# A decoder layer's beginning: three pairs projected into three banks, the second pair's scores in the turned probabilities' banks, cross-weight products inside the first batch

### Which function is being tuned?

```python
# B=8, S=256, D=128; self-attention H=16 heads of 64; context 512 rows; F=512; all float32
def attn(x, norm_scale, wq, wk, wv, w_out, b_out):
    h = rmsnorm(x, norm_scale)
    q, k, v = (einsum('bsd,dhe->bshe', h, w) for w in (wq, wk, wv))
    weights = softmax(einsum('bqhd,bkhd->bhqk', q * 64 ** -0.5, k))
    return einsum('bqhe,hed->bqd', einsum('bhqk,bkhd->bqhd', weights, v), w_out) + b_out

def xattn(ctx, q, Wk, Wv, bv, Wq, bq, Wo, bo):
    kp, vp, qp = ctx @ Wk, ctx @ Wv + bv, q @ Wq + bq
    return (softmax(qp @ kp.T / sqrt(128)) @ vp) @ Wo.T + bo

x = x + attn(layernorm(x), ...)
x = x + xattn(ctx, layernorm(x), ...)
x = x + quantised_ffn(layernorm(x), ...)      # uint8 activations, int8 weights, relu
```

### What was edited?

The beginning projects pairs 0, 1 and 2 into `q_bank`, `o_bank` and `acc_bank` without waiting for the splits between them, then runs V0 (a part of the values), the scores of pair 0 in the score banks, those of pair 1 in the two `pT` banks, and V2. The high parts of the weights' second halves, and their low parts, come after the four exponentials. wq, wk and wv are loaded in halves; w_out and the second batch's rows are issued ahead of the cross-attention weights. The cross-weight products become two side tasks of the first batch, XW in step 3 and XE in step 5. GpSimd widens `xbv` and adds the output bias after it has scaled the first four heads.

```diff
+PLACES["first"] |= {(3, 0): "XW", (5, 0): "XE"}
 TASKS = {kind: [places[k] for k in sorted(places)] for kind, places in PLACES.items()}
 TASKS["start"] = PREPARE
-PAIRED = ["TC", "TH", "TX", "QX", "TL"]
+PAIRED = ["TC", "TH", "TX", "QX", "TL", "XW"]
...
             load_rows(0, 0)
-            sp.dma_start(wq_sb, wq.rearrange("d h e -> d (h e)")).then_inc(load_wq, 16)
-            sp.dma_start(wv_sb, wv.rearrange("d h e -> d (h e)")).then_inc(load_wv, 16)
+            for half in range(2):
+                cols = slice(half * 512, half * 512 + 512)
+                sp.dma_start(wq_sb[:, cols], wq.rearrange("d h e -> d (h e)")[:, cols]).then_inc(load_wq[half], 16)
+                sp.dma_start(wv_sb[:, cols], wv.rearrange("d h e -> d (h e)")[:, cols]).then_inc(load_wv[half], 16)
+            load_rows(1, 1)
+            sp.dma_start(wo_sb[:], w_out.rearrange("h e d -> (h e) d").rearrange("(j p) d -> p j d", p=P)
...
-            def project_qk(pair, hp):
+            def project_qk(pair, hp, bank=q_bank):
...
-            def scores(parity):
+            def scores(parity, banks=score_bank):
...
+                elif task == "XW":
+                    pe.wait_ge(load_cross, 16 * 8)
+                    nc.tensor.matmul(side_bank[:, 0:D], xwq_sb[:], xwk_sb[:], start=True, stop=True)
+                    nc.tensor.matmul(side_bank[:, D:D + 1], xwk_sb[:], xbq_sb[:], start=True, stop=True)
+                    last = nc.tensor.transpose(side_bank[:, 2 * D:3 * D], xwo_sb[:], ident[:])
+                elif task == "XE":
+                    pe.wait_ge(bv_wide_done, 1)
+                    pe.wait_ge(xw_done, 2)
+                    nc.tensor.matmul(side_bank[:, 0:D], xwv_sb[:], xwoT[:], start=True, stop=True)
+                    last = nc.tensor.matmul(side_bank[:, D:2 * D], xbv_wide[:], xwoT[:], start=True, stop=True)
                 elif task[0] in "VW":
                     t, half = int(task[1]) // 2, int(task[1]) % 2
                     vp = p if task[0] == "V" else 1 - p
+                    if kind in ("start", "first"):
+                        pe.wait_ge(wv_done, half + 1)
...
+                if kind == "first" and j == 1:
+                    pe.wait_ge(wqk_lo_done, 4)
...
+                    if kind == "first" and j == 2:
+                        pe.wait_ge(load_wo, 16)
...
             project_qk(0, 0)
-            pe.wait_ge(load_cross, 16 * 8)
-            nc.tensor.matmul(pT_bank[0][:, 0:D], xwq_sb[:], xwk_sb[:], start=True, stop=True)
-            nc.tensor.matmul(pT_bank[0][:, D:D + 1], xwk_sb[:], xbq_sb[:], start=True, stop=True)
-            nc.tensor.transpose(pT_bank[0][:, 2 * D:3 * D], xwo_sb[:], ident[:]).then_inc(xw_raw, 1)
+            project_qk(1, 0, o_bank)
+            project_qk(2, 0, acc_bank)
+            side("start", -1, 0, 0, "V0")
             pe.wait_ge(q_lo_done, 1)
-            project_qk(1, 0)
             scores(0)
-            pe.wait_ge(wv_done, 1)
-            side("start", -1, 0, 0, "V0")
             pe.wait_ge(q_lo_done, 2)
-            project_qk(2, 0)
+            scores(1, pT_bank)
             side("start", -1, 0, 0, "V2")
-            pe.wait_ge(bv_wide_done, 1)
-            pe.wait_ge(xw_done, 3)
-            nc.tensor.matmul(pT_bank[1][:, 0:D], xwv_sb[:], xwoT[:], start=True, stop=True)
-            nc.tensor.matmul(pT_bank[1][:, D:2 * D], xbv_wide[:], xwoT[:], start=True, stop=True).then_inc(e_raw, 1)
-            pe.wait_ge(exp_done, 2)
-            scores(1)
-            pe.wait_ge(e_done, 2)
-            pe.wait_ge(load_wo, 16)
-            pe.wait_ge(wqk_lo_done, 4)
...
+                elif task == "XW":
+                    copy(c_hi[:], side_bank[:, 0:D], scale=XSCALE).then_inc(side_hi, 1)
...
+            load_keys(0)
             act.dma_start(scale_d[:], norm_scale.rearrange("(p a) -> p a", a=1)).then_inc(load_scale, 16)
+            load_keys(1)
...
+            def values_hi(half):
+                cols = slice(half * 512, half * 512 + 512)
+                act.wait_ge(load_wv[half], 16)
+                copy(wv_hi[:, cols], wv_sb[:, cols]).then_inc(wv_hi_done, 1)
+
+            act.wait_ge(load_wk[0], 16)
             weights_hi(1, 0)
-            act.wait_ge(load_wq, 16)
+            act.wait_ge(load_wq[0], 16)
             weights_hi(0, 0)
             act.wait_ge(load_scale, 16)
             side("start", -1, 0, "TH")
-            act.wait_ge(load_wv, 16)
-            copy(wv_hi[:], wv_sb).then_inc(wv_hi_done, 1)
+            values_hi(0)
             act.wait_ge(q_raw, 1)
             split_hi(0)
-            act.wait_ge(xw_raw, 1)
-            copy(c_hi[:], pT_bank[0][:, 0:D], scale=XSCALE).then_inc(c_hi_done, 1)
-            weights_hi(1, 1)
             act.wait_ge(q_raw, 2)
-            split_hi(1)
-            weights_hi(0, 1)
+            split_hi(1, o_bank)
+            side("start", -1, 0, "V0")
+
+            act.wait_ge(q_raw, 3)
+            act.wait_ge(score_raw, 2)
+            split_hi(0, acc_bank)
             act.wait_ge(max_done, 1)
             exps(0, 0)
             act.wait_ge(max_done, 2)
             exps(1, 1)
-            side("start", -1, 0, "V0")
-            act.wait_ge(q_raw, 3)
-            split_hi(0)
+            values_hi(1)
+            act.wait_ge(max_done, 3)
+            exps(0, 2, pT_bank)
+            act.wait_ge(max_done, 4)
+            exps(1, 3, pT_bank)
             side("start", -1, 0, "V2")
-            act.wait_ge(max_done, 3)
-            exps(0, 2)
-            act.wait_ge(max_done, 4)
-            exps(1, 3)
+            act.wait_ge(load_wk[1], 16)
+            weights_hi(1, 1)
+            act.wait_ge(load_wq[1], 16)
+            weights_hi(0, 1)
...
+                    elif task == "XW":
+                        nc.vector.scalar_tensor_tensor(out=c_lo[:], in0=side_bank[:, 0:D], scalar=XSCALE,
+                                                       in1=c_hi[:].bitcast(F32), op0=ALU.mult, op1=ALU.subtract
+                                                       ).then_inc(xw_done, 1)
+                        nc.vector.tensor_scalar(qx_bias[:], side_bank[:, D:D + 1], XSCALE, None, ALU.mult).then_inc(xw_done, 1)
+                        last = nc.vector.tensor_copy(xwoT[:], side_bank[:, 2 * D:3 * D])
...
+                elif task == "XE":
+                    dve.wait_ge(side_full, n + 1)
+                    nc.vector.tensor_tensor(xout_row[:], side_bank[:, D:2 * D], xbo_row[:], ALU.add).then_inc(e_done, 1)
+                    nc.vector.tensor_copy(e_sb[:], side_bank[:, 0:D]).then_inc(side_free, 1)
...
+            def values_lo(half):
+                cols = slice(half * 512, half * 512 + 512)
+                dve.wait_ge(wv_hi_done, half + 1)
+                subtract(wv_lo[:, cols], wv_sb[:, cols], wv_hi[:, cols]).then_inc(wv_done, 1)
+
+            values_lo(0)
             dve.wait_ge(q_hi_done, 1)
             split_lo(0)
-            dve.wait_ge(c_hi_done, 1)
-            nc.vector.scalar_tensor_tensor(out=c_lo[:], in0=pT_bank[0][:, 0:D], scalar=XSCALE, in1=c_hi[:].bitcast(F32),
-                                           op0=ALU.mult, op1=ALU.subtract).then_inc(xw_done, 1)
-            nc.vector.tensor_scalar(qx_bias[:], pT_bank[0][:, D:D + 1], XSCALE, None, ALU.mult).then_inc(xw_done, 1)
-            nc.vector.tensor_copy(xwoT[:], pT_bank[0][:, 2 * D:3 * D]).then_inc(xw_done, 1)
             dve.wait_ge(q_hi_done, 2)
-            split_lo(1)
+            split_lo(1, o_bank)
             for h in range(2):
                 dve.wait_ge(score_raw, h + 1)
                 maxima(h, h)
+            dve.wait_ge(q_hi_done, 3)
+            split_lo(0, acc_bank)
+            dve.wait_ge(score_raw, 3)
+            maxima(0, 2, pT_bank)
+            dve.wait_ge(exp_done, 1)
+            invert_sums(0)
+            dve.wait_ge(score_raw, 4)
+            maxima(1, 3, pT_bank)
+            dve.wait_ge(exp_done, 2)
+            invert_sums(1)
+            values_lo(1)
+            dve.wait_ge(exp_done, 3)
+            invert_sums(2)
             weights_lo(1, 1, 3)
             weights_lo(0, 1, 4)
-            for h in range(2):
-                dve.wait_ge(exp_done, h + 1)
-                invert_sums(h)
-            dve.wait_ge(q_hi_done, 3)
-            split_lo(0)
-            dve.wait_ge(e_raw, 1)
-            nc.vector.tensor_copy(e_sb[:], pT_bank[1][:, 0:D]).then_inc(e_done, 1)
-            nc.vector.tensor_tensor(xout_row[:], pT_bank[1][:, D:2 * D], xbo_row[:], ALU.add).then_inc(e_done, 1)
-            for h in range(2):
-                dve.wait_ge(score_raw, h + 3)
-                maxima(h, h + 2)
-            dve.wait_ge(exp_done, 3)
-            invert_sums(2)
...
+                pool.wait_ge(e_done, 1)
...
+            for h in range(4):
+                pool.wait_ge(rinv_done, h + 1)
+                scale_probs(h)
             pool.wait_ge(load_cross, 16 * 8)
             nc.gpsimd.tensor_copy(xbv_wide[:], xbv_sb[:].to_broadcast([P, P])).then_inc(bv_wide_done, 1)
```

(74 more changed lines are left out.)

### What did one profiled run look like?

How to read it: one execution, slowest core, us unless ns; L and a number is a source line. 1 busy time by engine, 2 the same in 40 slices (tenths; PEclk the granted TensorE clock), 3 DMA queues, 4 the chain that set the end, 5 groups by cost and what they waited for, 6 DMA issues and landing times.

```text
span 413.9 us, 9048 instructions
## 1 busy us (share of the span) xinstructions
PE 375.7 (91%) x2989; PEld 288.9 (70%) x2989; DVE 319.9 (77%) x778; ACT 260.4 (63%) x813; POOL 161.0 (39%) x177
## 2 busy tenths in 40 slices
PE   1879999999999999999999999999999989987646
PEld 0667777688767876787777776787688767765115
DVE  3677768877987698859887798779885979847982
ACT  3567667575667565766757565766576656825761
POOL 1344443444445244534445345435353443401000
PEclk9999999999999999999999999999999999999758
DMA  7500000001000010001000100001000000000003
GB/s 229 152 2 2 2 2 2 0 4 38 4 0 3 0 40 0 0 0 38 0 0 0 38 0 0 0 0 38 0 0 0 25 2 2 2 2 0 0 0 101
DMA packets 11877, 7.49 MB, mean 18 GB/s; under 512 B 1232, under 2 KB 11216, under 8 KB 11856
## 3 DMA queue, kind: packets, MB, share of 16 engines
q1 hardware_dynamic: 11568, 6.69, 5.5%
q10 hardware_dynamic: 288, 0.52, 0.4%
HBM read 6.16 MB, written 1.05 MB: 17 GB/s over the span
## 4 chain that ended last, share of the span: by engine, by line
PE 75%; DVE 10%; issue 8%; POOL 3%; ACT 2%; DMA 1%; DVEq 0%; POOLq 0%; ACTq 0%
PE o_bank L466 14%; PE score L447 13%; PE pT L457 12%; PE acc_bank L473 6%; PE q_bank L430 6%; PE q_bank L432 3%; PE q_bank L431 3%; PE side_bank L430 3%; PE side_bank L512 3%; PE side_bank L431 2%; PE side_bank L432 2%; DVE h_max L1183 2%; DVE negmax L870 2%; POOL rstd L1217 2%; PE side_bank L508 2%
## 5 line engine op out<-in xcount | busy, mean ns | idle before, releaser
L1226 POOL TENSOR_TENSOR prob<-prob,rinv 128x512 f32<-128x512 f32 x128 | 132.1, 1041 | 174.3 <-DVE rinv L874 174.3
L702 ACT ACTIVATE prob<-score,negmax 128x256 f32<-128x256 f32 x256 | 118.9, 475 | 80.9 <-DVE negmax L870 80.1
L870 DVE TENSOR_REDUCE negmax<-score 128x2 f32<-128x512 f32 x128 | 82.1, 683 | 44.6 <-PE score L447 44.6
L877 DVE COPY pT<-pT 128x512 f32<-128x512 f32 x128 | 86.3, 677 | 1.6
L457 PE MATMUL pT<-ident,prob 128*128 128x128 f32 x512 | 70.3, 280 | 0.1
L466 PE MATMUL o_bank<-pT,v_sb 128*64 128x256 f32 x512 | 69.4, 392 | 0.6 <-ACT oT L693 0.6
L457 PEld LDWEIGHTS pT<-ident,prob 128*128 128x128 f32 x512 | 54.9, 141 | 9.7 <-issue 0.9
L702 ACT ACTIVATION_READ_ACCUMULATOR prob<-score,negmax 128x1 f32 x256 | 52.5, 205 | 0.0
L693 ACT ACTIVATE q_hi<-q_bank 128x512 fp32r<-128x512 f32 x64 | 38.7, 604 | 19.2 <-PE q_bank L432 18.8
L862 DVE TENSOR_TENSOR q_lo<-q_bank,q_hi 128x512 fp32r<-128x512 f32 x64 | 43.6, 681 | 3.4 <-ACT q_hi L693 3.4
L430 PE MATMUL q_bank<-ht_hi,wqk_hi 128*128 128x256 f32 x128 | 43.1, 337 | 2.3 <-DVE ht_lo L931 1.1
(11 more groups left out here) (191 smaller groups left out, 584.6 us busy)
## 6 DMA issues: line engine op xcount, KB each, us to landing
c_sb<-in_ctx_dram SPq DMA_DIRECT2D x8, 256.0 KB, 2.9
x_sb<-in_x_dram SPq DMA_DIRECT2D x8, 128.0 KB, 3.4
out_dram<-xn_all SPq DMA_DIRECT2D x4, 256.0 KB, 2.3
big<-in_L_attn_wk_dram ACTq DMA_DIRECT2D x1, 512.0 KB, 4.1
big<-in_L_attn_wq_dram SPq DMA_DIRECT2D x1, 512.0 KB, 5.7
big<-in_L_attn_wv_dram SPq DMA_DIRECT2D x1, 512.0 KB, 6.7
wo_sb<-in_L_attn_w_out_dram SPq DMA_DIRECT2D x1, 512.0 KB, 6.3
w_sb<-in_L_ffn_w_dram SPq DMA_DIRECT2D x2, 256.0 KB, 4.6
```

The costliest lines, as they stand in the source:

```text
L702: last = nc.scalar.activation(prob[:, slot, t, :], score_bank[r][:, t * S:(t + 1) * S], ACT.Exp, bias=negmax[:, slot, t:t + 1], scale=1.0, ...
L870: nc.vector.tensor_reduce(negmax[:, slot], score_bank[r][:].rearrange("p (t k) -> p t k", k=S), X_AXIS, ALU.max, negate=True).then_inc(max ...
L877: nc.vector.tensor_copy(pT[:, slot].rearrange("p k q -> p (k q)"), pT_bank[r][:]).then_inc(pT_done, 1)
L1226: nc.gpsimd.tensor_tensor(prob[:, slot], prob[:, slot], rinv[:, slot].unsqueeze(2).to_broadcast([P, QT, S]), ALU.mult).then_inc(prob_done, 1)
```

### What were the times without the change?

| | |
|---|---|
| time, median of 3 runs | 416.82 us (416.47 to 416.96) |
| the profiled execution | 416.64 us, span 413.9 us |
| TensorE busy (PE) | 375.7 us, 91% |
| VectorE busy (DVE) | 319.9 us, 77% |
| ScalarE busy (ACT) | 260.4 us, 63% |
| GpSimd busy (POOL) | 161.0 us, 39% |
| chain that ended last | PE 75%, DVE 10%, issue 8%, POOL 3% |

### What was expected?

It took TensorE, full for 20 us of the first batch, and the engine-to-engine chain before it as the bound. Step 1 gains 1.4 us, added products cost 0.95 us: net 0.45 us, forecast 416.4 us, range 415.1 to 417.9.

### Did it help?

About level: a run takes 0.36% less time than it did.

The changed kernel takes 414.56 us (median of 6 runs, 414.15 to 415.26) against 416.33 us for the kernel before (6 runs, 415.6 to 416.96). The ratio is 0.9964, with a 95% interval of 0.9951 to 0.9976. The kernel before had a median of 416.82 us in its first three runs; three more beside the changed kernel brought it to 416.33 us. So the kernel before varies by over 1 us itself.

The account below looks back on a forecast made before the run.

Parts of the forecast that it names:

- the point at which it said the change would count: First batch: when step 1 can start its projection, 27.79 us before, forecast near 26.4 us.
- the sum from the first scores to step 1: Beginning: from first scores at 15.6 us through maxima, exponentials, weight splits and statistics to step 1 near 26.4 us.
- The loads: Beginning: the forecast's sum has no term for loading wk, wq and wv in halves.
- The order of the work: Beginning: second pair's scores no longer wait for first pair's exponentials, cross-weight products leave; step 1 starts 1.4 us earlier.
- The products XW and XE: First batch, where TensorE is full: five small products moved there cost about 0.95 us in all.
- TensorE's pace: Beginning: quick pace expected a few microseconds sooner, with scores in 0.95 instead of 1.62 us.
- The way to the other side: Beginning: quick pace no earlier, first scores about 17 us, front gains nothing, 417.8 us; slower by over 0.2%: chance 0.22.

### Why was the prediction too cautious?

The prediction was 416.4 us, with a range of 415.1 to 417.9 us; 414.56 us was measured. The direction was right, and so was the point at which it said the change would count, the start of step 1. The range was missed at its low end, and a result within 0.2% had been given the largest chance.

**The main cause of the measured outcome** is that the point at which the first batch's step 1 can start moved from 27.79 to 25.48 us, less 0.96 us of TensorE work moved behind it. By these numbers 1.35 us are left; 1.34 us are seen late in the trace, and the medians on one chip differ by 1.13 us (416.11 and 414.98 us). The table shows where the point moved, one profile each, in us:

| kernel | TensorE starts projecting | first scores finished | step 1 starts | from first scores to step 1 |
|---|---|---|---|---|
| before | 9.82 | 16.15 | 27.79 | 11.64 |
| changed | 9.02 | 15.38 | 25.48 | 10.10 |
| changed, profiled again | 9.21 | 14.62 | 24.73 | 10.11 |
| changed, wk loaded whole | 9.45 | 15.45 | 25.56 | 10.11 |
| changed, all loads as before | 9.70 | 16.25 | 26.36 | 10.11 |
| said in the prediction | | 15.6 | 26.4 | 10.8 |

Of the 2.31 us, 1.54 lie behind the first scores, and every profile with the whole new order has them, to 0.01 us: the second pair's exponentials follow the first pair's almost without a pause (18.54 instead of 22.43 us). The other 0.77 lie before, in an earlier start of TensorE and in the moment at which it becomes quick, and they differ from profile to profile.

**The step that failed: the sum from the first scores to step 1 was 0.7 us too long.** It gave 10.8 us, and four profiles measured 10.10 or 10.11 us. In the changed kernel's profile the four exponentials with half of V's weights between them took 5.0 us where the sum had 5.2; the copy and the late weight splits, 2.3 where it had 2.6; sums and statistics, 0.5 where it had 0.7; only the last piece, from the maxima to step 1, was right at 2.3. With 0.22 us at the first scores (15.38 against 15.6) this makes the 0.92 us by which step 1 was missed (25.48 against 26.4).

**The loads: a second step that failed, hidden by luck.** The sum gave them nothing, though the diff cuts wk, wq and wv into halves and the chain before began with 4.33 us of waiting for x. With the new order and all loads as before the first scores finished at 16.25 us, 0.65 us later than the sum had it, and this cancels against the 0.7 us too much behind them: step 1 starts at 26.36 us, next to the 26.4 us said. With the loads of the change the first scores came at 15.38 us, and the cancelling was gone. In the time the loads are worth about 0.49 us (415.47 us with the old ones, 414.98 us with the new), an estimate, as the intervals of the two overlap.

In five profiles with wk in halves the statistics on x began at 4.11 to 4.49 us, in three with wk whole at 4.73 to 5.10 us; the means differ by 0.51 us. Only wk's cut was tried alone: it moved x by 0.70 us in the kernel before and by 0.43 us in the changed one. The Trainium skill, page "DMA: Bandwidth & Descriptors", section "Queues, rings and completion order", says that each DMA engine takes turns between the queues that have work, a packet at a time; x and wk stand on two queues, and smaller turns of wk beside x agree with the trace, though no run took wk's bytes and its packet size apart. Little of the early x reached the time. With wk whole in the changed kernel it took 415.02 us, 1.17 us under the kernel before on its chip, as much as the changed kernel gains on another. With wk in halves in the kernel before, the first projection gained 0.29 of 0.70 us, as the whole wq was usable only at 7.72 us, and the second gained 0.17 us behind a wait for eight small loads. With all loads as before wq landed at 7.88 us and held the first projection back to 9.70 us; in the kernel before it was usable at 6.96 us and held nothing back. The cut of wq may thus be the part that counts, but it was not tried alone.

**The order of the work, said to gain 1.4 us at that point: right in size, in part by luck.** With the old loads it gained 1.43 us: 1.53 behind the first scores, which themselves finished 0.10 us later than before. That the forecast comes so close is the cancelling above. Both bank changes are needed for it. With the second pair's scores back in the score banks the kernel took 417.61 us, with the three projections through one bank 417.45 us: each alone undone puts that point over 2.3 us later (28.03 and 27.82 us), behind the 27.79 us of the kernel before. The late weight splits are then still on the chain, and after an idle time on TensorE (2.8 and 1.4 us) twelve score matmuls took 1.67 and 1.58 us instead of 0.95; the moved products are paid for besides. Whether the order of the splits and the products' new place are needed too was not tried.

**The products XW and XE, said to cost 0.95 us where TensorE is full: right.** They took 0.51 and 0.44 us, and the lead fell from 2.34 to 1.83 and then to 1.38 us.

**TensorE's pace: the direction was right, its size left to chance.** The prediction had the quick pace come "a few microseconds sooner". It came at about 14.2 us in one profile of the changed kernel, at 12.4 us in another and at about 15.4 us with the old loads, where it had come at 16.6 us before. What it gave back went into V0 and the two projections put ahead of the first scores: from TensorE's start to their end it took 6.36, 5.41 and 6.55 us in these three, and 6.33 us in the kernel before. The way to the other side, with the quick pace no earlier and the kernel at 417.8 us, did not happen.

**The remaining distance** is no mechanism. The forecast was counted from 416.82 us, the median of three runs, where six gave 416.33 us: 0.49 us. Another 0.49 us of the profiled difference stands in the last stage, which takes 6.49 or 7.01 us in two profiles of the same program. With the 0.92 us at step 1 they make up the 1.84 us between forecast and measurement to within 0.1 us.

### What carries over to other kernels?

When projections, scores and exponentials go hand over hand through one buffer each, look for buffers that are idle in the beginning (here the banks of turned probabilities, of outputs and of the sum): the worth is that the slowest engine gets its pieces in one run. Read the first wait of the chain too, which loads travel beside it and in what size, and ask whether something else in the same queue is waiting for a later load; an early input is worth only what the next wait lets through. When a point in time comes out as forecast, check the pieces of the sum too: here two errors of 0.65 and 0.7 us cancelled in one run and not in the other. Work that is moved out of an idle stretch into a full one costs its whole duration there, so set it against the gain.

### What did the hardware show that was not expected?

The granted clock reads 1.00 from 9 to 14 us in the window view of the changed kernel, while the matmuls of that stretch took 0.21 us each for 256 columns, twice the later 0.12 us. In the first stretch of this kernel the pace is to be read from the durations, and the column only after it has once changed (it reads 0.57 from 21 to 25 us, where eight transposes took 1.97 instead of 1.02 us).

The moment of the change is not a property of the program. Two profiles of the same kernel became quick at 14.2 and 12.4 us. The Trainium skill, page "TensorE: Matmul & The Clock Gate", part 1, says that the change to the quick pace at the start of a kernel varies by half a microsecond from run to run; that it varies agrees with the trace, but here it was 1.8 us, and the first maxima moved by 0.76 us with it. Single profiles are no measure of a half per cent change: 31 runs of the kernel before, on one chip, lay between 415.37 and 417.92 us.

A drop to the slow pace cost nothing where it fell into a wait. In the changed kernel TensorE turned the first probabilities at the slow pace (1.97 us for eight transposes from 21.54 us, 1.02 us when quick) while step 1 waited for VectorE until 25.48 us anyway. In the old order with wk in halves the same fell between 25 and 29 us and delayed step 1 to 28.16 us.
